# Layer 2 of a graph network with a state-space scan: rotated column order, a bias in three bf16 parts, and half of the state products on GpSimd

## The chip, the core and the metric

One core of a Trainium2 chip runs the whole program: TensorE (PE in the rows; its weight loads are PEld), VectorE (DVE), ScalarE (ACT), GpSimd (POOL), and SyncE (SP), which issues every DMA. The metric is the device time of one execution in microseconds. The kernel before took 3132.63 us, the median of 3 runs (3131.97 to 3135.61).

## The reference, cut to what matters

```python
h = jnp.maximum(_layernorm(x, axis=-1), 0.0)
x = x + _L0_gnn_ref(h, adj, L0_gnn_W, L0_gnn_B)   # where(adj < 1, exp(-2 (1/adj - 1)^2), 0) @ (h W + B)
h = jnp.maximum(_layernorm(x, axis=-1), 0.0)
x = x + _L1_gnn_ref(h, adj, ...)
# _L1_gnn_ref:
h = jax.nn.relu(adj @ x @ gcn_w + gcn_b)
h = (h - mu) * lax.rsqrt(var + EPS) * ln_g + ln_b
xz = h @ w_in                       # xc and z, 256 channels each
u = silu(causal convolution of xc with 4 taps + conv_b)
dbc = u @ w_xp                      # dt (8), B (16), C (16)
dt = softplus(dbc[:, :8] @ w_dt + b_dt)
hst = exp(dt * A) * hst + dt * B * u        # scan over the 8192 rows, 16 states a channel
y = (sum over the states of hst * C + u * D_skip) * silu(z)
out = y @ w_out
```

x is 8192 x 128 and adj is 8192 x 8192, all in fp32; the adjacency is read once for each of the two layers.

## The kernel before, in words

**Layer 1** (up to about 1500 us) walks over 16 groups of 512 rows and, in a group, over 16 steps of 512 columns. It is not changed. In groups 1 to 15 it stores the transposed block of every fourth step (k % 4 == 2) in `rows_turned`, so that layer 2 can read it ready-made.

**Layer 2** walks over the same 16 groups and 16 steps a group. In a *plain* step SP loads 512 x 512 of adj into one of four slots (L899), PE transposes it in four banks' worth of 4 transposes each (b = 0 to 3, L1283), ACT copies each bank to `whole` (L1126), and PE multiplies the 4 blocks of the step before with `h2` into the accumulator (L1302). In a *raw* step SP loads the stored block (L897), and there is neither a transposition nor a copy. Raw are steps 2, 6, 10 and 14 of groups 1 to 15.

Beside the product of group g run two more stages, step by step in the same loop:

- **prep(g)** finishes group g-1. In step 1 ACT copies the accumulator to `at` (L1021); in step 2 PE multiplies with gcn_w and adds the bias, a product of a row of ones with the bias row in fp32 (L1314, L1315); layer norm follows in steps 2 to 4 (ACT L1032 and L1042, DVE L1151 to L1162); PE transposes in step 5 (L1324) and multiplies with w_in in steps 6 to 9 (L1331). In steps 7 and 8 (on DVE at the end of steps 6 and 7) the convolution is three chained DVE operations for each half (L1172), which ACT's exp (L1006) waits for. u comes in step 9, B and C in step 10, dt in steps 12 to 15 (L1202).
- **items(g)** is the scan for group g-2, an item for each of the 16 states. ACT makes `da` (L1110), DVE scans (L1231, two halves), makes the next item's input `dbu` (L1216, "feed"), and multiplies the states with C (L1240, "weigh"). POOL adds the product to y (L946) and keeps the last state (L947). Where k % 4 == 1 POOL makes the product itself (L938) ahead of its addition. There are two buffers each of `hs` and `hc`, so the scan of item k waits until POOL has kept the state of item k-2.

POOL also multiplies y with sz in step 0 (L987) and starts the next y in step 12 (L993). Each engine runs its own list of instructions in order, and semaphores are all that ties them. Groups 3 to 14 are a loop over pairs of groups (`walk`); groups 0 to 2 and 15 to 18 are written out. Groups 16 and 17 have no product; there POOL makes all products (L957) and PE adds them (L1356).

Of the kernel before, what the change touches and what calls it, by code (L numbers as in the profile page):

```python
# [22 lines left out]
BF16 = mybir.dt.bfloat16  # L23
# [3 lines left out]
P = 128  # L27
# [25 lines left out]
QUAD = 4  # L53
POOL_ITEM = 1
# [5 lines left out]
RAWS = K // KEEP  # L60


def raw(g, k):

    return k % KEEP == KEPT and not (isinstance(g, int) and g == 0)


def raw_no(g, k):

    return RAWS * (g - 1) + (k + KEEP - 1 - KEPT) // KEEP  # L70


def plain_no(g, k):

    if isinstance(g, int) and g == 0:
        return k
    return K + (K - RAWS) * (g - 1) + k - (k + KEEP - 1 - KEPT) // KEEP
# [556 lines left out]
def parameters(nc, both, sem, gcn_w, gcn_b, ln_g, ln_b, w_in, conv_w, conv_b, w_xp, w_dt, b_dt, a_log,  # L634
# [8 lines left out]
    ones_row = sb("ones_row", [1, P])  # L643
# [52 lines left out]
def layer2(nc, ctx, sem, adj, p, out, h2, adj_slot, ident, done, last_steps, rows_turned):  # L696
# [11 lines left out]
    ones_row = p["ones_row"]  # L708
# [62 lines left out]
    def by_pool(k):  # L771

        return k % QUAD == POOL_ITEM

    def products(g, k):

        return (K - K // QUAD) * (g - 2) + k - (k + QUAD - 1 - POOL_ITEM) // QUAD
# [10 lines left out]
    kept_rows = adj_slot[:, KEPT].rearrange("p r c -> p (r c)")  # L788
# [3 lines left out]
    at_ready = sem("at_ready")  # L792
    gcn_ps = sem("gcn_ps")
# [78 lines left out]
    def sync(sp):  # L872
        def spread(g, par, quad):

            if tail(g) and (g > G or quad > 1):
                after(sp, tail_ready, K * (g - G) + QUAD * (quad - 1))
            else:
                after(sp, hc_ready, products(g, QUAD * (quad - 1)))
            for part in range(2):
# [5 lines left out]
        def body(g, par):  # L885
            for k in range(K):
                if product_in(g):

                    if isinstance(g, int) and K * g + k < SLOTS:
                        sp.wait_ge(done["turned"], 2 * (K * G + k - SLOTS + 1))  # L890
                    elif raw(g, k):
                        sp.wait_ge(mm_done, K * g + k - SLOTS + 1)
                    else:
                        back = 3 if isinstance(g, int) and (g == 0 or g == 1 and k < KEPT) else 2
                        sp.wait_ge(turned, JB * (plain_no(g, k) - back))
                    if raw(g, k):
                        sp.dma_start(kept_rows, rows_turned[g, k // KEEP]).then_inc(adj_here[k % SLOTS], 16)  # L897
                    else:
                        sp.dma_start(adj_slot[:, k % SLOTS], adj_v[g, :, :, k * CW:(k + 1) * CW]  # L899
# [29 lines left out]
    def gpsimd(pool):  # L929
        def add_item(g, par, k):  # L930
# [3 lines left out]
            if by_pool(k):  # L934
# [4 lines left out]
                pool.wait_ge(pool_hc, K // QUAD * (g - 2) + k // QUAD + 1)  # L939
# [61 lines left out]
    def scalar(act):  # L1001
# [138 lines left out]
    def vector(dve):  # L1140
# [3 lines left out]
        nc.vector.tensor_scalar(a_sb[:, :, :], a_sb[:, :, :], -1.0, None, ALU.mult).then_inc(a_ready, 1)  # L1144

# [126 lines left out]
    def tensor(pe):  # L1272
# [3 lines left out]
        def turn(g, k, b):  # L1276
            n = JB * plain_no(g, k) + b
# [9 lines left out]
        def multiply(g, k, b):  # L1287
# [18 lines left out]
        def prep(g, par, k):  # L1306


            if k == 2:
                pe.wait_ge(at_ready, g)  # L1310
                after(pe, dt_arg, H * (g - 1))
                for r in range(RB):
                    part = misc[:, r * D:(r + 1) * D]
                    nc.tensor.matmul(part, ones_row[:, :], gcn_b_row[:, :], start=True, stop=False)  # L1314
# [60 lines left out]
        def body(g, par):  # L1375
# [102 lines left out]
```

## Time and profile before

| what | value |
|---|---|
| median of 3 runs | 3132.63 us (3131.97 to 3135.61) |
| the profiled execution's own time | 3130.01 us |
| its span on the core | 3128.2 us |
| mean granted TensorE clock | 0.974 of full |
| busy in the span: PE, DVE, ACT, POOL | 2950.8, 2741.5, 2456.7, 1289.4 us |
| PE products of layer 2 from `whole` (L1302) | 1568 records, 740.9 us |
| POOL additions to y (L946) | 224, mean 2361 ns |
| DVE products of the states with C (L1240) | 168, mean 1288 ns |

The span is the time from the first to the last instruction of the profiled execution; 1.8 us of that execution lie around it. An fp32 product has two records on PE. In a timeline row, the third number in square brackets at the end is the idle time of the engine before the row, with what ended it; rows of equal instructions in a row are merged (x8). Where "start to start" is said, it is the difference of two rows' starts, since an engine's records overlap by about 0.1 us.

### The profile page before, as it was taken

The page shows a single profiled execution, that of the slowest core. Times are in us where ns is not written, and L with a number is a line of the kernel's source. Part 1 is how long each engine was busy: PE and PEld are TensorE (multiplying, and loading weights), DVE is VectorE, ACT ScalarE, POOL GpSimd, SP SyncE. Part 2 cuts the span into 40 slices and gives each one's busy share as a digit, 9 for nine tenths or more (in the row PEclk, how much of TensorE's full clock was granted, in tenths as well). Part 3 has the DMA queues.
Part 4 walks back from the last instruction along what each step waited for, and adds up shares of the span by engine and source line. Part 5 has one row for each costly group of instructions (what it writes and reads, how often), then busy time and mean ns, then how long its engine had stood idle before and what let it go on. Part 6 is the DMA issues. An engine that isn't in the chain of part 4 may idle for free.

```text
span 3128.2 us, 40518 instructions
## 1 busy us (share of the span) xinstructions
PE 2950.8 (94%) x12544; PEld 1711.4 (55%) x12544; DVE 2741.5 (88%) x2216; ACT 2456.7 (79%) x2784; POOL 1289.4 (41%) x928
## 2 busy tenths in 40 slices
PE   4999999999999999999999999999999999999865
PEld 3655555555555555555655555555555555555422
DVE  7999999999999999996018999998999989999987
ACT  5899999999999999997457666776767677666642
POOL 2421212222222212222004566665666656566645
PEclk7999999999999999999999999999999999999987
DMA  7488778888787778775667777876777867777531
GB/s 229 155 253 238 241 231 259 246 246 244 239 248 238 239 235 260 237 246 181 192 216 278 292 277 259 313 273 247 289 268 282 291 255 285 266 276 286 207 115 64
DMA packets 315100, 758.29 MB, mean 242 GB/s; under 512 B 14825, under 2 KB 49138, under 8 KB 283250
## 3 DMA queue, kind: packets, MB, share of 16 engines
q1 hardware_dynamic: 314994, 757.20, 73.0%
q14 instruction: 78, 0.64, 0.1%
q8 instruction: 28, 0.46, 0.1%
HBM read 684.79 MB, written 72.35 MB: 242 GB/s over the span
## 4 chain that ended last, share of the span: by engine, by line
ACT 28%; PE 27%; issue 23%; DVE 15%; DMA 2%; POOL 2%; SPq 1%; DVEq 1%; ACTq 0%; POOLq 0%
PE ps_layer L1302 14%; ACT edge L390 9%; ACT edge L384 9%; DVE hs L1231 6%; PE ps_layer L1283 6%; ACT edge L371 5%; ACT edge L378 3%; DMA adj_slot<-in_adj_dram 2%; PE ps_layer L601 2%; DVE hc L1240 1%; DVE ps_layer L1216 1%; DVE conv L1172 1%; PE ps_layer L589 1%; PE ps_layer L1331 1%; POOL whole L957 1%
## 5 line engine op out<-in xcount | busy, mean ns | idle before, releaser
L601 PE MATMUL ps_layer<-edge,msg 128*128 128x512 f32 x2048 | 920.2, 592 | 1.4 <-DVE msg L447 1.4
L1302 PE MATMUL ps_layer<-whole,h 128*128 128x512 f32 x1568 | 740.9, 603 | 0.0
L946 POOL TENSOR_TENSOR y<-y,hc 128x1024 f32<-128x1024 f32 x224 | 528.8, 2361 | 508.9 <-DVE hc L1240 500.1
L1126 ACT ACTIVATE whole<-ps_layer 128x512 f32<-128x512 f32 x784 | 424.4, 594 | 327.4 <-PE ps_layer L1283 304.0
L484 DVE SCALAR_TENSOR_TENSOR edge<-edge 128x2048 f32<-128x2048 f32 x256 | 601.0, 2347 | 75.5 <-ACT edge L390 73.9
L1231 DVE TENSOR_TENSOR_SCAN hs<-da,state,ps_layer 128x512 f32<-128x512 f32 x512 | 626.3, 1264 | 23.9 <-ACT da L1110 8.8
L589 PEld LDWEIGHTS ps_layer<-ident,adj_slot 128*128 128x128 f32 x4096 | 459.7, 142 | 244.7 <-ACT edge L384 131.9
L589 PE MATMUL ps_layer<-ident,adj_slot 128*128 128x128 f32 x4096 | 518.0, 279 | 76.6 <-DVE adj_slot L454 46.7
L601 PEld LDWEIGHTS ps_layer<-edge,msg 128*128 128x128 f32 x2048 | 369.7, 190 | 372.2 <-issue 370.4
L371 ACT ACTIVATE edge<-edge 128x2048 f32<-128x2048 f32 x256 | 493.3, 1927 | 1.9 <-DVE edge L484 1.9
L1283 PEld LDWEIGHTS ps_layer<-ident,adj_slot 128*128 128x128 f32 x3136 | 368.1, 142 | 230.1 <-issue 193.9
L390 ACT ACTIVATE edge<-edge 128x2048 f32<-128x2048 f32 x256 | 491.0, 1918 | 2.0
L454 DVE SCALAR_TENSOR_TENSOR adj_slot<-adj_slot 128x2048 f32<-128x2048 f32 x196 | 451.5, 2304 | 25.1 <-DMA adj_slot<-in_adj_dram 24.8
L1283 PE MATMUL ps_layer<-ident,adj_slot 128*128 128x128 f32 x3136 | 413.9, 276 | 26.6 <-ACT whole L1126 26.6
L1110 ACT ACTIVATE da<-dt,a_sb 128x512 f32<-128x512 f32 x512 | 340.9, 720 | 96.1 <-DVE hs L1231 39.5
L1302 PEld LDWEIGHTS ps_layer<-whole,h 128*128 128x128 f32 x1568 | 278.2, 193 | 251.5 <-issue 200.4
L384 ACT ACTIVATE edge<-ps_layer 128x1024 f32<-128x1024 f32 x392 | 380.4, 1026 | 34.3 <-PE ps_layer L589 30.3
L119 POOL TENSOR_TENSOR mean<-stats 128x4 f32<-128x4 f32 x16 | 32.8, 2048 | 814.4 <-DVE stats L503 814.4
L1216 DVE TENSOR_TENSOR ps_layer<-ps_layer,bc_sb 128x1024 f32<-128x1024 f32 x256 | 315.5, 1232 | 16.9 <-DVE ps_layer L1207 2.3
L1302 PE MATMUL ps_layer<-adj_slot,h 128*128 128x512 f32 x480 | 225.8, 593 | 0.0
L1240 DVE TENSOR_TENSOR hc<-hs,bc_sb 128x1024 f32<-128x1024 f32 x168 | 216.4, 1288 | 6.5 <-DVE conv L1172 6.2
L1356 PE MATMUL ps_layer<-whole,ident 128*128 128x512 f32 x128 | 86.0, 808 | 64.2 <-POOL whole L957 64.2
(112 smaller groups left out, 2349.6 us busy)
## 6 DMA issues: line engine op xcount, KB each, us to landing
adj_slot<-in_adj_dram SPq DMA_DIRECT2D x452, 1024.0 KB, 7.6
bc_sb<-bc_rows SPq DMA_DIRECT2D x128, 1024.0 KB, 7.0
rows_turned<-stage SPq DMA_DIRECT2D x60, 1024.0 KB, 9.0
adj_slot<-rows_turned SPq DMA_DIRECT2D x60, 1024.0 KB, 4.9
x_both<-in_x_dram SPq DMA_DIRECT2D x16, 256.0 KB, 8.4
out_dram<-x_both SPq DMA_DIRECT2D x16, 256.0 KB, 2.5
og<-out_dram SPq DMA_DIRECT2D x16, 256.0 KB, 5.1
out_dram<-og SPq DMA_DIRECT2D x16, 256.0 KB, 10.4
```

The source lines that it names most:

```text
L371: nc.scalar.activation(e, e, ACT.Exp, scale=-2.0, bias=-2.0).then_inc(edge_ready, 1)
L384: nc.scalar.activation(edge[:, k % EDGES, s * 2 * BANK:(s + 1) * 2 * BANK], slot_of(g, k, s), ACT.Ln, bias=TINY).then_inc(ln_done, 1)
L390: nc.scalar.activation(e, e, ACT.Exp, scale=-1.0).then_inc(recip_done, 1)
L454: nc.vector.scalar_tensor_tensor(out=a, in0=a, scalar=1.0, in1=a, op0=ALU.is_lt, op1=ALU.mult).then_inc(masked, 1)
L484: nc.vector.scalar_tensor_tensor(out=e, in0=e, scalar=2.0, in1=e, op0=ALU.subtract, op1=ALU.mult).then_inc(expo_done, 1)
L589: ins = nc.tensor.transpose(slot_of(g, k, s)[:, b * GR + r * P:b * GR + (r + 1) * P], adj_slot[:, k % SLOTS, r, (2 * s + b) * P:(2 * s + b ...
L601: ins = nc.tensor.matmul(acc, msg[:, j, :], edge[:, k % EDGES, b * GR:(b + 1) * GR], start=(j == 0), stop=(j == N // P - 1))
L946: nc.gpsimd.tensor_tensor(v, v, hc[:, k % 2], ALU.add).then_inc(y_added, 1)
L1126: nc.scalar.activation(whole[:, k % 2, b, :], bank(b % 2), ACT.Identity).then_inc(kept, 1)
L1231: nc.vector.tensor_tensor_scan(hs[:, b, h, :], da[:, k % RATES, h, :], dbu[:, h, :], state[:, k, h:h + 1], ALU.mult, ALU.add).then_inc(sca ...
L1283: ins = nc.tensor.transpose(bank(b % 2)[:, r * P:(r + 1) * P], adj_slot[:, k % SLOTS, r, b * P:(b + 1) * P], ident[:, :])
L1302: ins = nc.tensor.matmul(acc, h2[:, j, :], rows, start=first, stop=last)
```

## The change

There are three edits, and only layer 2 computes differently in order or place.

1. **Rotated columns.** In groups 1 to 15 step k works on column (k + 2) % 16. The stored blocks are the same ones, so the raw steps are now 0, 4, 8 and 12. The stored block goes to the slot of its step, SP's wait for a free slot follows what lay in it before, and ACT's wait on the multiplications is left out in raw steps.
2. **Bias in bf16.** The bias row is split on DVE into three bf16 parts that add up to it, once at the start of layer 2; three small DMAs put them on three partitions, and the product that adds the bias is 3 x 128 by 3 x 128 in bf16.
3. **Every second product on POOL.** `by_pool` is k % 2 == 1, so POOL makes the product for 8 items of 16 in place of 4, and DVE for 8 in place of 12. SP, which refills the buffer of B and C, now waits for POOL's products as well.

```diff
+PARTS = 3
+POOL_EACH = 2
 POOL_ITEM = 1
+KEPT_STEPS = tuple(range(KEPT, K, KEEP))
+RAWS = len(KEPT_STEPS)
...
+def column(g, k):
+
+    return k if isinstance(g, int) and g == 0 else (k + KEPT) % K
...
+def raw_at(g, k):
+
+    if k < 0 and isinstance(g, int):
+        g -= 1
+    return raw(g, column(g, k % K))
...
     def by_pool(k):
 
-        return k % QUAD == POOL_ITEM
+        return k % POOL_EACH == POOL_ITEM
...
                 after(sp, hc_ready, products(g, QUAD * (quad - 1)))
+                sp.sem_inc(bc_settled, 1)
+                after(sp, pool_hc, K // POOL_EACH * (g - 2) + QUAD // POOL_EACH * (quad - 1))
...
-                    elif raw(g, k):
+                    elif raw_at(g, k - SLOTS):
                         sp.wait_ge(mm_done, K * g + k - SLOTS + 1)
...
+                    if raw(g, c):
+                        sp.dma_start(kept_rows[k % SLOTS], rows_turned[g, c // KEEP]
+                                     ).then_inc(adj_here[k % SLOTS], 16)
                     else:
-                        sp.dma_start(adj_slot[:, k % SLOTS], adj_v[g, :, :, k * CW:(k + 1) * CW]
+                        sp.dma_start(adj_slot[:, k % SLOTS], adj_v[g, :, :, c * CW:(c + 1) * CW]
...
-                pool.wait_ge(pool_hc, K // QUAD * (g - 2) + k // QUAD + 1)
+                pool.wait_ge(pool_hc, K // POOL_EACH * (g - 2) + k // POOL_EACH + 1)
...
-                    after(act, mm_done, K * g + k - 1)
+                    if not raw(g, column(g, k)):
+                        after(act, mm_done, K * g + k - 1)
                 for b in range(JB):
-                    if product_in(g) and not raw(g, k):
-                        act.wait_ge(turned, JB * plain_no(g, k) + b + 1)
+                    if product_in(g) and not raw(g, column(g, k)):
+                        act.wait_ge(turned, JB * plain2_no(g, k) + b + 1)
...
-                    nc.tensor.matmul(part, ones_row[:, :], gcn_b_row[:, :], start=True, stop=False)
+                    nc.tensor.matmul(part, ones_rows[:, :], gcn_b_rows[:, :], start=True, stop=False)
```

**POOL, items 6 to 8 of the loop's first group, before.** y<-y,hc is the addition, hc<-hs,bc_sb the product, and ISA and REGISTER_ALU rows set up a wait.

```order
L941 REGISTER_ALU
L946 TENSOR_TENSOR y<-y,hc 128x1024 [waits y_added,hc_ready]
L947 COPY state<-hs 128x2
L941 REGISTER_ALU
L943 REGISTER_ALU [waits hc_ready]
L946 TENSOR_TENSOR y<-y,hc 128x1024 [waits y_added]
```

The same place after.

```order
L982 REGISTER_ALU
L987 TENSOR_TENSOR y<-y,hc 128x1024 [waits y_added,hc_ready]
L988 COPY state<-hs 128x2
L976 ISA
L979 TENSOR_TENSOR hc<-hs,bc_sb 128x1024 [waits y_added,bc_here1,scanned]
L984 REGISTER_ALU [waits pool_hc]
```

Item 7 has its product on POOL now, directly ahead of its addition, and it starts as soon as the scan of item 7 is done.

**DVE, step 7 of the loop's first group, before:** the feed of item 8, the second half's convolution (three operations, each waiting for the one before), and the weigh of item 7.

```order
L1216 TENSOR_TENSOR ps_layer<-ps_layer,bc_sb 128x1024 [waits scanned]
L1167 REGISTER_ALU
L1172 SCALAR_TENSOR_TENSOR conv<-xc,conv_w_sb,conv 128x512 [waits dt_ready,hist_ready,xz_ready]
L94 REGISTER_ALU
L1172 SCALAR_TENSOR_TENSOR conv<-xc,conv_w_sb,conv 128x512 [waits v_own2]
L94 REGISTER_ALU
L1172 SCALAR_TENSOR_TENSOR conv<-xc,conv_w_sb,conv 128x512 [waits v_own2]
L1179 REGISTER_ALU
L1240 TENSOR_TENSOR hc<-hs,bc_sb 128x1024 [waits conv_done,y_added,scanned]
```

The same place after.

```order
L1265 TENSOR_TENSOR ps_layer<-ps_layer,bc_sb 128x1024 [waits scanned]
L1216 REGISTER_ALU
L1221 SCALAR_TENSOR_TENSOR conv<-xc,conv_w_sb,conv 128x512 [waits dt_ready,hist_ready,xz_ready]
L116 REGISTER_ALU
L1221 SCALAR_TENSOR_TENSOR conv<-xc,conv_w_sb,conv 128x512 [waits v_own2]
L116 REGISTER_ALU
L1221 SCALAR_TENSOR_TENSOR conv<-xc,conv_w_sb,conv 128x512 [waits v_own2]
L1228 REGISTER_ALU
L1276 REGISTER_ALU [waits conv_done,state_kept]
```

The weigh behind the convolution is gone; the convolution itself stands where it stood.

**PE, the top of the loop, before:** step 0 of group 3 is plain.

```order
L83 ISA [waits adj2_here0]
L1283 MATMUL ps_layer<-ident,adj_slot 128x128 [waits kept2]
L1283 MATMUL ps_layer<-ident,adj_slot 128x128 x3
L1283 MATMUL ps_layer<-ident,adj_slot 128x128 [waits kept2]
L1283 MATMUL ps_layer<-ident,adj_slot 128x128 x3
L1300 ISA
L1302 MATMUL ps_layer<-whole,h 128x512 [waits kept2]
```

The same place after.

```order
L1352 MATMUL ps_layer<-whole,h 128x512 [waits kept2]
L1350 REGISTER_ALU
L1352 MATMUL ps_layer<-whole,h 128x512 [waits kept2]
L1350 REGISTER_ALU
L1352 MATMUL ps_layer<-whole,h 128x512 [waits kept2]
L1350 REGISTER_ALU
L1352 MATMUL ps_layer<-whole,h 128x512 [waits kept2]
L1328 ISA
L105 ISA [waits adj2_here1]
L1332 MATMUL ps_layer<-ident,adj_slot 128x128 [waits kept2]
```

Step 0 has only the four multiplications of the last step of the group before, and the first transpositions are those of step 1.

## Rows read from the trace of the kernel before

**Rows 1.** PE waits, 1520 to 3010: engine, line, waited for: total, times, longest.

```profile
PE ps_layer L1283 <- ACT whole L1126: 26.3, 6, 5.6
```

**Rows 2.** Busy by stretch: PE, PEld, DVE, ACT, POOL (x), PEclk, DMA, GB/s.

```profile
1700.00:2700.00 1000.00, 974.12 (x3976) 551.73 (x3975) 937.69 (x951) 685.88 (x1170) 619.19 (x431) 0.98 0.76 276
```

**Rows 3.** PE timeline: start, us, line, tiles, count, idle before.

```profile
1927.47 1.97 PE L1283 MATMUL ps_layer<-ident,adj_slot 128*128 128x128 f32 x8 [5.44 <-ACT whole L1126]
...
1939.14 0.48 PE L1314 MATMUL ps_layer<-gcn_b_row,ones_row 1*128 1x128 f32 x2
1939.55 0.49 PE L1315 MATMUL ps_layer<-gcn_w_sb,at 128*128 128x128 f32 x2
...
2028.67 0.48 PE L1314 MATMUL ps_layer<-gcn_b_row,ones_row 1*128 1x128 f32 x2
...
2113.84 1.97 PE L1283 MATMUL ps_layer<-ident,adj_slot 128*128 128x128 f32 x8 [5.16 <-ACT whole L1126]
```

**Rows 4.** ACT timeline, loop turn before group 5.

```profile
1926.82 1.09 ACT L1126 ACTIVATE whole<-ps_layer 128x512 f32<-128x512 f32 x2 [4.89 <-issue]
```

**Rows 5.** Busy by stretch again, just behind that turn.

```profile
1928.00:1930.00 2.00, 2.00 (x8) 1.57 (x7) 0.75 (x1) 2.00 (x4) 2.00 (x1) 0.50 0.02 4
```

**Rows 6.** PE timeline, group 6, step 9.

```profile
2067.77 1.04 PE L1283 MATMUL ps_layer<-ident,adj_slot 128*128 128x128 f32 x8
2068.65 1.88 PE L1302 MATMUL ps_layer<-whole,h 128*128 128x512 f32 x4
2070.37 1.02 PE L1331 MATMUL ps_layer<-at,w_in_sb 128*128 128x512 f32 x2
2071.22 1.04 PE L1283 MATMUL ps_layer<-ident,adj_slot 128*128 128x128 f32 x8
```

**Rows 7.** ACT timeline, group 6, steps 8 and 9.

```profile
2068.38 0.63 ACT L1006 ACTIVATE sig<-conv 128x512 f32<-128x512 f32 x1 [0.99 <-DVE conv L1172]
...
2070.01 1.07 ACT L1126 ACTIVATE whole<-ps_layer 128x512 f32<-128x512 f32 x2
```

**Rows 8.** DVE timeline, group 6, step 7.

```profile
2064.89 1.23 DVE L1216 TENSOR_TENSOR ps_layer<-ps_layer,bc_sb 128x1024 f32<-128x1024 f32 x1
2066.03 2.32 DVE L1172 SCALAR_TENSOR_TENSOR conv<-xc,conv_w_sb,conv 128x512 f32<-128x512 f32 x3
2068.57 1.22 DVE L1240 TENSOR_TENSOR hc<-hs,bc_sb 128x1024 f32<-128x1024 f32 x1 [0.22 <-DVE conv L1172]
```

**Rows 9.** POOL timeline, group 6, item 5.

```profile
2053.92 2.36 POOL L938 TENSOR_TENSOR hc<-hs,bc_sb 128x1024 f32<-128x1024 f32 x1
2056.43 2.37 POOL L946 TENSOR_TENSOR y<-y,hc 128x1024 f32<-128x1024 f32 x1 [0.16 <-POOL hc L938]
```

**Rows 10.** DVE, POOL timelines; by tile conv, 2985 to 3003: min/median/max ns.

```profile
1748.96 2.52 DVE L1240 TENSOR_TENSOR hc<-hs,bc_sb 128x1024 f32<-128x1024 f32 x1
...
1748.04 2.36 POOL L987 TENSOR_TENSOR y<-y,sz 128x1024 f32<-128x1024 f32 x1
...
2989.07 2.36 POOL L957 TENSOR_TENSOR whole<-hs,bc_sb 128x1024 f32<-128x1024 f32 x1 [1.54 <-DVE hs L1231]
2991.37 0.65 POOL L959 COPY state<-hs 128x2 f32<-128x2 f32 x1
...
L1172 DVE SCALAR_TENSOR_TENSOR conv<-xc,conv_w_sb,conv x6: 751/752/1715, 2990.3 to 3000.1; 128x512 f32<-128x512 f32 x6
```

**Rows 11.** ACT, then PE timeline, group 6, steps 4 and 5.

```profile
2044.87 1.65 ACT L1042 ACTIVATE hn<-hn,work,root 128x128 f32<-128x128 f32 x4
...
2048.37 0.60 PE L1324 MATMUL ps_layer<-ident,hn 128*128 128x128 f32 x4
```

**Rows 12.** DVE timeline, group 5 (just after a loop turn), step 7.

```profile
1973.25 2.31 DVE L1172 SCALAR_TENSOR_TENSOR conv<-xc,conv_w_sb,conv 128x512 f32<-128x512 f32 x3
```

**Rows 13.** DMA issues, 2005.5 to 2008; by line L899, 1700 to 2700.

```profile
adj_slot<-in_adj_dram SPq DMA_DIRECT2D x1, 1024.0 KB, 9.7
...
DMA to landing us min/median/max: 6.1/9.0/13.1
```

More of the change, by code:

```diff
@@ L59 @@
 KEPT = 2
-RAWS = K // KEEP
+KEPT_STEPS = tuple(range(KEPT, K, KEEP))
+RAWS = len(KEPT_STEPS)
 def raw(g, k):
-    return k % KEEP == KEPT and not (isinstance(g, int) and g == 0)
+    return k in KEPT_STEPS and not (isinstance(g, int) and g == 0)
 def raw_no(g, k):
-    return RAWS * (g - 1) + (k + KEEP - 1 - KEPT) // KEEP
+    return RAWS * (g - 1) + sum(step < k for step in KEPT_STEPS)
 def plain_no(g, k):
@@ L76, in plain_no, with plain2_no @@
         return k
-    return K + (K - RAWS) * (g - 1) + k - (k + KEEP - 1 - KEPT) // KEEP
+    return K + (K - RAWS) * (g - 1) + k - sum(step < k for step in KEPT_STEPS)
+def column(g, k):
+    return k if isinstance(g, int) and g == 0 else (k + KEPT) % K
+def plain2_no(g, k):
+    if isinstance(g, int) and g == 0:
+        return k
+    return K + (K - RAWS) * (g - 1) + sum(column(g, step) not in KEPT_STEPS for step in range(k))
+def raw_at(g, k):
+    if k < 0 and isinstance(g, int):
+        g -= 1
+    return raw(g, column(g, k % K))
 def after(eng, sem, count):
@@ L787, in layer2 @@
     adj_here = [sem(f"adj2_here{i}") for i in range(SLOTS)]
-    kept_rows = adj_slot[:, KEPT].rearrange("p r c -> p (r c)")
+    kept_rows = [adj_slot[:, slot].rearrange("p r c -> p (r c)") for slot in range(SLOTS)]
+    slot_free = sem("slot_free")
     turned = sem("turned2")
@@ L887, in body @@
                 if product_in(g):
+                    c = column(g, k)
                     if isinstance(g, int) and K * g + k < SLOTS:
                         sp.wait_ge(done["turned"], 2 * (K * G + k - SLOTS + 1))
-                    elif raw(g, k):
+                    elif raw_at(g, k - SLOTS):
                         sp.wait_ge(mm_done, K * g + k - SLOTS + 1)
                     else:
[L894 to L897, printed above, removed]
+                        since = sum(not raw_at(g, step) for step in range(k - SLOTS + 1, k))
+                        sp.wait_ge(turned, JB * (plain2_no(g, k) - since))
+                    if not isinstance(g, int) and c == 0:
+                        sp.sem_inc(slot_free, 1)
+                    if raw(g, c):
+                        sp.dma_start(kept_rows[k % SLOTS], rows_turned[g, c // KEEP]
+                                     ).then_inc(adj_here[k % SLOTS], 16)
                     else:
-                        sp.dma_start(adj_slot[:, k % SLOTS], adj_v[g, :, :, k * CW:(k + 1) * CW]
+                        sp.dma_start(adj_slot[:, k % SLOTS], adj_v[g, :, :, c * CW:(c + 1) * CW]
                                      ).then_inc(adj_here[k % SLOTS], 16)
@@ L917, in body @@
                     last_steps["keep"](sp)
+                if isinstance(g, int) and (g, k) == (0, K // 2):
+                    sp.wait_ge(b_part, PARTS)
+                    for n in range(PARTS):
+                        sp.dma_start(gcn_b_rows[n:n + 1, :], gcn_b_parts[:, n, :]).then_inc(b_rows, 16)
                 if k == ROWS_AT + 2 and final_in(g + 1):
@@ L1276, in turn @@
         def turn(g, k, b):
[L1277 removed]
+            n = JB * plain2_no(g, k) + b
             if b == 0:
@@ L1380, in body @@
                 for b in range(JB):
-                    if product_in(g) and not raw(g, k):
+                    if product_in(g) and not raw(g, column(g, k)):
                         turn(g, k, b)
```

36 lines of the change are left out of this document (27 added, 9 removed).

## The prediction

> **What bounds the kernel now.** I read the waits of PE first, then the busy time by stretch, then the timelines of single steps. In layer 2 PE is the engine that the others follow. Its only long waits before the tail are 26.3 us, 6 times, for ACT's copies [rows 1], and over 1000 us in the middle it is busy for 974 of them [rows 2]. The reader is to see that DVE is close behind with 938. A group without a loop turn takes 89.53 us (2028.67 less 1939.14 [rows 3]), and PE has no wait in it.
>
> Five of PE's six waits, all but 0.4 of the 26.3 us, stand at the five turns of the loop over pairs of groups. ACT starts its next body 4.89 us late, for nothing that the profile shows ("issue") [rows 4], and PE idles 5.44 and 5.16 us [rows 3]. Behind such an idle time the granted clock is 0.50, that is 1.2 of 2.4 GHz [rows 5], and eight transpositions take 1.97 us [rows 3] in place of 1.04 [rows 6]. A pair of groups takes 186.37 us (2113.84 less 1927.47 [rows 3]), so a turn costs 186.37 - 2 x 89.53 = 7.3 us, of which some 2.1 are the clock.
>
> So the change can gain where PE has less to do (bias) and at the turns. DVE's load matters only where PE waits in the end for something that DVE made. The third edit is to be judged there, and by what the extra POOL work does to DVE.
>
> **Bias: a gain.** A bias product takes 0.41 us from start to start (1939.55 less 1939.14 [rows 3]), and there are four in a group. No row shows a bf16 product. The nearest is the 128 x 128 transposition: eight in 0.88 us (2068.65 less 2067.77 [rows 6]), 0.11 each. The bounds are 0.41 (nothing gained) and 0 (all of it); I take 0.11, since both move 128 columns in one record. That is 4 x 0.30 = 1.2 us a group, 16 x 1.2 = 19.2 us; the bounds are 0 and 26. Splitting the bias is a few operations on 128 numbers and three tiny DMAs at the start of layer 2, where DVE has nothing else to do: nothing.
>
> **Rotation: a small gain, and PE comes earlier.** The number of steps of each kind stays. At a turn PE can now do 1.72 us more (two products, 2070.37 less 2068.65 [rows 6]) before it needs ACT, but it then needs ACT's copy of the accumulator. That stands behind two da operations (1.3 us) in ACT's list, where before the first half of an eviction (0.5 us) was enough. I take 0.4 us a turn, 5 x 0.4 = 2 us; the bounds are -1 and +1.7 a turn. More matters elsewhere. A raw step lacks two turn pairs, 2 x 0.88 = 1.76 us. At step 9 PE has had three raw steps (0, 4, 8) where it had two (2, 6). With the bias it arrives 1.76 + 1.2 = 2.96 us earlier in its group, and so at step 5 (0 and 4 against 2).
>
> **Half of the products on POOL: a loss.** DVE loses 4 x 1.22 us a group [rows 8], which by itself is worth nothing on PE. Before step 9 two of the four products (items 15 and 3) are gone: with 1.14 from start to start, as the feed of the same shape has (2066.03 less 2064.89 [rows 8]), DVE is 2.28 us earlier there.
>
> Against it stands the port that DVE and POOL share. The weigh at 1748.96 took 2.52 us in place of 1.22, and it ended some 1.2 us after POOL's y times sz (1748.04 + 2.36) [rows 10]. So DVE waited for POOL to finish. In the tail the first operation of a convolution took 1.715 us in place of 0.752 while POOL's product ran, and POOL's copy, begun at 2991.37, took 0.65 us [rows 10]: it waited in turn for DVE's operation and went in between the first and the second. Both operations that were hit read two tiles of SBUF.
>
> The Trainium skill (SBUF — State Buffer, "Who interferes with whom") has a rule that speaks against this change: a VectorE instruction with two SBUF inputs and a GpSimd instruction that reads SBUF exclude each other, and the second one is blocked until the first has finished. By that rule, the trace agrees, and the sum comes out as below; by the view that work moved off DVE is simply gone it would be 45 us lower.
>
> Now step 7, where DVE makes the second half of the convolution. Before, item 7 was DVE's and POOL had nothing at that time. Now POOL's product of item 7 begins as the scan ends and lasts 2.36 us, and its addition follows in 0.16 us and lasts 2.37 [rows 9]. The convolution is due 1.2 us after the scan (the feed lies between), so it waits 1.2 us. Its first operation runs 0.75 us. The addition, which asks for the port meanwhile, goes in before the second, and that waits 2.34 us more. The convolution's end is 3.5 us later than without the collision.
>
> Behind it ACT waits: it did 0.99 us already [rows 7], then makes exp and ln and only then evicts the bank that PE needs for its second turn pair of step 9. In group 6 that first eviction ended at 2070.01 + 0.54 = 2070.55, and PE wanted it at 2071.22 [rows 6, 7]: 0.67 us to spare. After: -0.67 + 2.96 (PE earlier) - 2.28 (DVE earlier) + 1.2 + 2.34 = 3.55 us of new idle time. In step 0 the weigh of item 0 meets y times sz, which POOL now reaches later, behind its product and addition of item 15: 1.3 us more, as at 1748.96 [rows 10]. Together 4.85 us a group.
>
> A part of it shows in step 5 already: ACT's hn ended at 2044.87 + 1.65 = 2046.52 and PE took it at 2048.37 [rows 11], 1.85 us to spare; after, -1.85 + 2.96 - 1.14 + 1.3 = 1.3 us idle. It is contained in the 4.85, since PE then reaches step 9 later by as much.
>
> Behind a turn DVE is ahead. In group 5 the convolution ended at 1973.25 + 2.31 = 1975.56 [rows 12]. PE's turn pair stood 89.53 before 2071.22, at 1981.69. ACT's exp to first eviction takes 2.17 us (2070.55 less 2068.38), so 3.96 us were to spare. After: 1.2 + 2.34 + 0.88 (PE's shorter way from w_in's first product) = 4.42, an idle time of 0.5. I take 1.0, since the first half can meet an addition too; the bounds are 0 and 2.4. This goes for the five groups behind a turn and for group 2, the first with items; 4.85 goes for the other 8 of the 14.
>
> **The clock.** An idle time of 5 us lowered it and cost 2.1 us. No row shows what one of 3.55 us does, so I take half, 1.05, in the 8 groups: 8.4 us; the bounds are 0 and 14 x 2.1 = 29.
>
> **Sum.** 8 x 4.85 + 6 x 1.0 - 19.2 - 2 + 8.4 = +32 us on the profiled execution's own 3130.0 (3128.2 of span and 1.8 around it): 3162. The median lies 2.6 above that execution, so **3164.6, say 3164**. The tail (groups 16 and 17) has all products on POOL before and after, and I leave it.
>
> **Rivals.**
>
> *The addition does not get in between.* If DVE's chained operations keep the port, or POOL is late, 2.34 us fall away in 8 groups (18.7) and the 6.0 and the 8.4 with them. That gives 3164 - 33 = 3131, no change. For it: the copy that went in between was a short one. Against: it did go in between twice, by the tail's rows [rows 10].
>
> *DVE's relief wins.* If the collisions are rare, PE has its bias gain of 19.2 and 2 at the turns, and the 0.67 to spare pays what is left of the earlier PE (2.96 - 2.28): 3132.6 - 21 = 3111, faster. For it: DVE's load is 94% of PE's stretch [rows 2], and it loses 5 us a group. Against: POOL is then busy for (619 + 11 x 9.4) / 1000, over 70% of the time, and step 7 has its product by construction.
>
> *The transfer for step 1 is late.* Step 0 is now short and its load waits for the products of step 12, so four transfers leave within 2 us: the stored block, two for B and C, and that of step 1. In the present order the last of three landed after 9.7 us, and the longest of all took 13.1 [rows 13]. By the step lengths it leaves 8.5 us before the group and is needed 3.4 after it, 11.9 in all. With one more megabyte ahead I get 9.7 + 2.5 = 12.2: 0.3 us late, up to 1.2 for 13.1. Times 14 that is 4 to 17 us. With the clock falling at every new stall (20 us more) the time is 3164 + 11 + 20 = 3195.
>
> *The bias product gains nothing* (bf16 between fp32 products costs as much): 3164 + 19 = 3183.
>
> **How the numbers follow.** The forecast has 0.60, the first rival 0.13, the second 0.12, the late transfer with the clock 0.11, the bias 0.04. The range 3118 to 3202 leaves out half of the second rival and the worst of the third. The forecast's own range is 3142 to 3190. A measurement of this kernel tells 0.2% (6 us) from no change. Faster by more has the second rival and a share of the first, 0.12 + 0.03 = 0.15; within 0.2% another part of the first and the forecast's edge, 0.09; slower has 0.76.
>
> **What would show it.** Right: PE idles for ACT's copy in step 9 of most groups, 2 to 5 us; one of the three convolution operations of step 7 takes about 2 us and another over 3, and ACT's exp waits longer for them; POOL's L938 group has twice its count; a bias product takes some 0.1 us; the raw steps are 0, 4, 8 and 12. Wrong: convolution operations that keep 752 ns, or a group shorter than 89.5 us. PE waits for a DMA in step 1 would speak for the transfer, and a bias record of 0.4 us for the last rival.

## The result and the profile after

The changed kernel takes 3191.93 us (3190.60 to 3194.42, 4 runs), the kernel before 3134.12 us (3131.97 to 3137.65, 4 runs) beside it. The ratio is 1.0184, 95% interval 1.0168 to 1.0199: slower by 58 us. That lies in the range of 3118 to 3202, but 28 us above the forecast of 3164, so nearly half of the loss was not in the sum. The span of the profiled execution is 3190.9 us (3128.2 before).

Line numbers of the kernel after are higher. L1332 is the transposition, L1352 the multiplication from `whole`, L1366 the bias product, L1376 the transposition of hn, L1168 and L1083 are ACT's copy to `whole` and its hn, L979 and L987 are POOL's product and addition, L1221 is the convolution, L1265 the feed, L1289 the weigh. In the kernels of the experiments the same lines stand a few lines lower or higher.

PE's waits after, 1520 to 3010 us (engine, tile, line, what it waited for: total us, times, longest); the view answers to [rows 1]:

```profile
PE ps_layer L1376 <- ACT hn L1083: 39.9, 13, 4.5
PE ps_layer L1332 <- ACT whole L1168: 31.6, 25, 2.9
PE ps_layer L1352 <- ACT at L1062: 17.3, 5, 3.8
PE ps_layer L1332 <- DMA adj_slot<-in_adj_dram: 2.3, 4, 1.0
```

Where PE waited for ACT almost only at the loop turns, it now waits for ACT in three places. PE waits for hn in step 5 of 13 groups, for the copy in step 9, and at the turns for `at` (L1062).

PE's busy time by stretch, from the first bias product of group 1 to that of group 16 (stretch, its length, PE busy with its records, PE clock, DMA share, GB/s): before, and then after.

```profile
1575.30:2965.70 1390.40, 1353.95 (x5509) 0.98 0.75 271
```

```profile
1575.90:3032.20 1456.30, 1356.68 (x5457) 0.98 0.72 259
```

The 15 groups take 65.9 us more. PE's idle time grew from 36.5 to 99.6 us, by 63.2. Its busy time grew by 2.7, although the bias product became cheaper, so PE also ran at the lower clock for longer.

DVE's groups of instructions by shape, 1520 to 3010 us (line, operation, tiles, shapes, count | busy us, mean ns | idle before). Before:

```profile
L1172 DVE SCALAR_TENSOR_TENSOR conv<-xc,conv_w_sb,conv 128x512 f32<-128x512 f32 x96 | 74.0, 771 | 22.9 <-ACT xc L1062 20.6
...
L146 DVE TENSOR_TENSOR work<-root 128x4 f32<-128x4 f32 x16 | 3.5, 220 | 8.3 <-ACT root L1038 8.3
...
L148 DVE TENSOR_SCALAR work<-work 128x4 f32<-128x4 f32 x16 | 2.7, 170 | 0.5
```

After:

```profile
L1265 DVE TENSOR_TENSOR ps_layer<-ps_layer,bc_sb 128x1024 f32<-128x1024 f32 x223 | 274.8, 1232 | 13.3 <-DVE ps_layer L1256 2.3 <-DMA bc_sb<-bc_rows 0.8
...
L1221 DVE SCALAR_TENSOR_TENSOR conv<-xc,conv_w_sb,conv 128x512 f32<-128x512 f32 x90 | 110.8, 1231 | 23.8 <-ACT xc L1103 21.5
L170 DVE TENSOR_SCALAR work<-work 128x4 f32<-128x4 f32 x15 | 31.9, 2126 | 0.5
...
L168 DVE TENSOR_TENSOR work<-root 128x4 f32<-128x4 f32 x15 | 18.8, 1256 | 2.8 <-ACT root L1079 2.8
```

The convolution's operations went from 771 to 1231 ns on average. That was forecast. Two operations on 128 x 4 numbers went from 220 to 1256 and from 170 to 2126 ns. That was not. They are the first and the third step of the root's refinement in the layer norm (`newton_steps`). The feed, which reads one tile of PSUM and one of SBUF, takes 1232 ns on average, as before (1.23 us in [rows 8]).

DVE, then POOL, in step 4 of group 9:

```profile
2359.77 1.23 DVE L1265 TENSOR_TENSOR ps_layer<-ps_layer,bc_sb 128x1024 f32<-128x1024 f32 x1
2360.91 1.35 DVE L168 TENSOR_TENSOR work<-root 128x4 f32<-128x4 f32 x1
2362.30 0.16 DVE L169 TENSOR_TENSOR work<-work,var 128x4 f32<-128x4 f32 x1
2362.49 2.28 DVE L170 TENSOR_SCALAR work<-work 128x4 f32<-128x4 f32 x1
...
2365.00 0.16 DVE L1211 SCALAR_TENSOR_TENSOR work<-mean,root 128x4 f32<-128x4 f32 x1
...
2359.90 2.34 POOL L979 TENSOR_TENSOR hc<-hs,bc_sb 128x1024 f32<-128x1024 f32 x1
2362.40 2.35 POOL L987 TENSOR_TENSOR y<-y,hc 128x1024 f32<-128x1024 f32 x1 [0.16 <-POOL hc L979]
```

POOL's product of item 3 starts at 2359.90 and ends at 2362.24 (2359.90 + 2.34). DVE's L168, begun at 2360.91, ends with it. L169 gets through in the gap of 0.16 us before the addition. L170 then lasts as long as the addition, until 2364.77. The chain takes 3.3 us longer, ACT's hn hangs on it, and PE takes hn next. Before, item 3 was weighed by DVE behind this chain, and POOL stood idle while the chain ran. In group 6 of the kernel before ACT's hn starts at 2044.87 [rows 11], and POOL's next instruction only at 2046.14:

```profile
2046.14 2.37 POOL L946 TENSOR_TENSOR y<-y,hc 128x1024 f32<-128x1024 f32 x1 [3.21 <-DVE hc L1240]
```

The collision in step 7 of the same group, by tile conv (count: min/median/max ns):

```profile
L1221 DVE SCALAR_TENSOR_TENSOR conv<-xc,conv_w_sb,conv x3: 752/1882/2719, 2385.2 to 2389.9; 128x512 f32<-128x512 f32 x3
```

What ACT and PE did behind it, by the timelines:

```profile
2390.66 0.63 ACT L1047 ACTIVATE sig<-conv 128x512 f32<-128x512 f32 x1 [5.13 <-DVE conv L1221]
...
2392.92 1.14 PE L1332 MATMUL ps_layer<-ident,adj_slot 128*128 128x128 f32 x8 [2.85 <-ACT whole L1168]
```

The first operation (1.88 us, from 2385.2) waited for the end of POOL's product (2384.19 to 2386.54), the second (2.72 us, from 2387.1) for the addition that went in between (2386.70 to 2389.29), and the third had its 0.75. ACT's exp waited 5.13 us for them, and PE 2.85 us in step 9 where it had no wait in a group without a turn.

### The profile page after: what moved, and what is told of

Same layout as the page of the kernel before. It is cut to its first block, busy times and chain, and to the rows that moved or that the text cites. A ratio compares the mean times of both kernels' runs of the same rounds, so it can differ in the third digit from the quotient of the medians.

```text
span 3190.9 us, 40332 instructions
## 1 busy us (share of the span) xinstructions
PE 2948.9 (92%) x12480; PEld 1703.3 (53%) x12480; DVE 2790.6 (87%) x2165; ACT 2452.6 (77%) x2784; POOL 1420.2 (45%) x984
## 4 chain that ended last, share of the span: by engine, by line
issue 41%; ACT 25%; POOL 16%; PE 9%; DVE 4%; DMA 2%; SPq 1%; POOLq 0%; ACTq 0%; DVEq 0%
ACT edge L412 9%; ACT edge L406 8%; POOL hc L979 8%; POOL y L987 4%; ACT edge L393 4%; ACT edge L400 3%; PE ps_layer L1352 3%; DMA adj_slot<-in_adj_dram 2%; PE ps_layer L623 2%; PE ps_layer L1332 1%; POOL state L988 1%; POOL y L1034 1%; PE ps_layer L611 1%; DVE edge L506 1%; DVE adj_slot L476 1%
## 5 line engine op out<-in xcount | busy, mean ns | idle before, releaser
L987 POOL TENSOR_TENSOR y<-y,hc 128x1024 f32<-128x1024 f32 x224 | 543.1, 2425 | 437.1 <-DVE hc L1289 420.0
L1352 PE MATMUL ps_layer<-whole,h 128*128 128x512 f32 x1568 | 724.0, 594 | 0.0
L1168 ACT ACTIVATE whole<-ps_layer 128x512 f32<-128x512 f32 x784 | 424.7, 593 | 338.9 <-PE ps_layer L1332 337.4
L611 PE MATMUL ps_layer<-ident,adj_slot 128*128 128x128 f32 x4096 | 520.2, 280 | 76.2 <-DVE adj_slot L476 47.3
L1332 PEld LDWEIGHTS ps_layer<-ident,adj_slot 128*128 128x128 f32 x3136 | 368.9, 143 | 242.0 <-issue 174.7
L1332 PE MATMUL ps_layer<-ident,adj_slot 128*128 128x128 f32 x3136 | 421.3, 278 | 34.4 <-ACT whole L1168 31.9
L1352 PEld LDWEIGHTS ps_layer<-whole,h 128*128 128x128 f32 x1568 | 275.6, 190 | 250.0 <-issue 203.4
L1265 DVE TENSOR_TENSOR ps_layer<-ps_layer,bc_sb 128x1024 f32<-128x1024 f32 x256 | 315.5, 1233 | 17.6 <-DVE ps_layer L1256 2.3
L979 POOL TENSOR_TENSOR hc<-hs,bc_sb 128x1024 f32<-128x1024 f32 x112 | 264.3, 2359 | 3.4 <-DVE hs L1280 2.6
L1352 PE MATMUL ps_layer<-adj_slot,h 128*128 128x512 f32 x480 | 240.6, 626 | 17.3 <-ACT at L1062 17.3
L1289 DVE TENSOR_TENSOR hc<-hs,bc_sb 128x1024 f32<-128x1024 f32 x112 | 161.5, 1442 | 3.1 <-DVE conv L1221 3.1
```

The lines of the kernel that those rows point to most:

```text
L611: ins = nc.tensor.transpose(slot_of(g, k, s)[:, b * GR + r * P:b * GR + (r + 1) * P], adj_slot[:, k % SLOTS, r, (2 * s + b) * P:(2 * s + b ...
L979: nc.gpsimd.tensor_tensor(hc[:, k % 2], hs[:, k % 2], row_of(k, 1), ALU.mult).then_inc(pool_hc, 1)
L987: nc.gpsimd.tensor_tensor(v, v, hc[:, k % 2], ALU.add).then_inc(y_added, 1)
L1332: ins = nc.tensor.transpose(bank(b % 2)[:, r * P:(r + 1) * P], adj_slot[:, k % SLOTS, r, b * P:(b + 1) * P], ident[:, :])
L1352: ins = nc.tensor.matmul(acc, h2[:, c * JB + b, :], rows, start=first, stop=last)
```

## The experiments

Times are medians. Each ratio is to the kernel before, timed beside the experiment on the same chip (3133.06 to 3135.94 us); in brackets is the 95% interval.

**1. The third edit taken back (e1_items4), and alone (e2_pool_only).** `by_pool` and the counts read their items from a tuple; the wait of SP for POOL's products stays.

```diff
-        return k % POOL_EACH == POOL_ITEM
+        return k in POOL_ITEMS
```

Here `POOL_ITEMS` is (1, 5, 9, 13).

> The changed kernel with GpSimd's products back at items 1, 5, 9 and 13; the rotated order and the bf16 bias stay. Theory P (the loss is GpSimd's products of items 3 and 7 meeting VectorE's chained operations: the normalisation's root in step 4 and the convolution in step 7): the root operations are back at 0.16 us, the convolution operations at 0.75 us, no wait of PE for hn over 1 us, and the bias gains about 1.0 us in 16 groups: 3110 to 3120 us. Rival R (the rotated order by itself brings PE too early to steps 5 and 9 and costs at the loop turns): PE keeps waits for ACT there, 3140 us or more.

Measured: 3116.52 us, ratio 0.9946 [0.9930, 0.9963], as theory P has it. So the first two edits gain 18 us, and the third costs 75 on top of them. DVE's groups in this kernel, and PE's wait in step 5, 1520 to 3010 us:

```profile
L1226 DVE SCALAR_TENSOR_TENSOR conv<-xc,conv_w_sb,conv 128x512 f32<-128x512 f32 x96 | 73.8, 769 | 21.5 <-ACT xc L1108 19.3
...
L167 DVE TENSOR_TENSOR work<-root 128x4 f32<-128x4 f32 x16 | 3.5, 217 | 2.8 <-ACT root L1084 2.8
...
L169 DVE TENSOR_SCALAR work<-work 128x4 f32<-128x4 f32 x16 | 2.7, 170 | 0.6
```

```profile
PE ps_layer L1381 <- DVE og L1309: 8.5, 8, 1.5
```

Convolution and root are back at 769, 217 and 170 ns. PE has a wait of up to 1.5 us left in step 5, for og (an addition to the output rows of an earlier group), which DVE makes behind the root chain.

> The kernel before with the third edit alone: GpSimd's products at the odd items, the old column order and the fp32 bias. Theory P: the same collisions (root operations 1.3 and 2.3 us, the second half's convolution over 5 us in all). Where PE waits in the end, the chain over VectorE sets the group, so bias and order save nothing: nearly the changed kernel's time, 3175 to 3192 us. Rival S (the edits' costs add up): the third edit costs the 58 us plus the 18 to 20 that bias and order gain, 3205 to 3215 us.

Measured: 3199.80 us, 1.0207 [1.0190, 1.0224]. It lies between the two expectations, so neither is right. Alone the third edit costs 65 us. With it in place the first two gain 8 us instead of 18. The reason is a wait: by the view of the kernel's stretches that follows below for e1_items4, PE's idle time in the 15 groups is 87.3 us in e2_pool_only and 99.6 in the changed kernel, 12.3 us more with the first two edits.

PE's busy time by stretch in e1_items4, first bias product of group 1 to that of group 16:

```profile
1575.50:2953.40 1377.90, 1335.84 (x5457) 0.99 0.75 274
```

Idle time is 42.1 us here and 99.6 in the changed kernel; busy time is 1335.84 and 1356.68. The same instructions run on PE in both, so the third edit costs 57.5 us of waiting in these groups, and the 20.8 us of longer busy time are put down to the lower clock.

**2. Two products back on DVE (e3_not37), or all eight on POOL but two of them later (e4_held37).** The first is `POOL_ITEMS = (1, 5, 9, 11, 13, 15)`. The second is the changed kernel with

```diff
                 after(pool, y_added, m - 1)
+                if k == 3 and prep_in(g):
+                    pool.wait_ge(mean_root, g)
+                if k == 7 and prep_in(g):
+                    pool.wait_ge(conv_done, H * g)
                 nc.gpsimd.tensor_tensor(hc[:, k % 2], hs[:, k % 2], row_of(k, 1), ALU.mult)
```

> The changed kernel with VectorE making the products of items 3 and 7; GpSimd makes those of 1, 5, 9, 11, 13 and 15. Theory P: the two collisions that PE waits for are gone although GpSimd still has six products of 16: within 5 us of the kernel with four (3110 to 3122 us). Rival N (what counts is how many products GpSimd makes, anywhere): halfway between four and eight, some 3150 us.

> The changed kernel with all eight products on GpSimd, but that of item 3 starts only when VectorE's root chain of step 4 is done, and that of item 7 only when the convolution of step 7 is done. Theory P: the work on GpSimd is the same and the collisions are gone: root operations 0.16 us, convolution operations 0.75 us, 3105 to 3125 us. Rival N (GpSimd's amount of work, or a late y or state, costs): as slow as the changed kernel or slower, 3185 us or more, with VectorE waiting for the state of item 3 or 7.

Measured: 3116.12 us, 0.9942 [0.9925, 0.9958], for e3_not37, and 3117.68 us, 0.9952 [0.9935, 0.9969], for e4_held37. Both meet theory P. The amount of work on POOL costs nothing that can be measured. The moment at which two of the products run makes up all of the 75 us, within the intervals. Collisions that nobody waits for stay and cost nothing. In e4_held37, by DVE's groups, 1520 to 3010 us:

```profile
L1293 DVE TENSOR_TENSOR hc<-hs,bc_sb 128x1024 f32<-128x1024 f32 x112 | 171.9, 1535 | 3.1 <-DVE conv L1225 3.1
...
L1244 DVE TENSOR_TENSOR sz<-zr,sig 128x1024 f32<-128x1024 f32 x16 | 35.5, 2217 | 16.2 <-ACT sig L1059 16.0
```

The weigh has 1535 ns where the kernel before has 1288, sz 2217 where it has 1215, and the time is that of the kernel with four products. Convolution and root are back at 769, 217 and 170 ns.

**3. One collision at a time (e5_not3, e6_not7).** `POOL_ITEMS` without 3, and without 7.

> The changed kernel with VectorE making the product of item 3, GpSimd those of 1, 5, 7, 9, 11, 13 and 15. Theory A (two collisions of nearly equal size: in step 4 the root's operations lose 1.1 + 2.1 = 3.2 us a group, in step 7 the convolution loses 3.1): about half of the 75 us between the changed kernel and the one without both, 3150 to 3160 us. Rival B (the forecast's account: the convolution is all of it, the root chain is swallowed by time to spare): hardly better than the changed kernel, 3180 us or more.

> The changed kernel with VectorE making the product of item 7, GpSimd those of 1, 3, 5, 9, 11, 13 and 15. Theory A (two collisions of nearly equal size): 3145 to 3160 us, with PE's waits for hn in step 5 still there and none over 1.5 us for the copy in step 9. Rival B (the convolution is all of it): within 10 us of the kernel without both, 3126 us or less.

Measured: 3174.37 us, 1.0124 [1.0107, 1.0140], without item 3, and 3151.28 us, 1.0049 [1.0032, 1.0066], without item 7. Without item 3 neither theory holds: the time lies 14 us above theory A and 6 below rival B. Without item 7 theory A holds, in the time and in the waits: PE waits for hn in step 5, and for the copy in step 9 never longer than 0.4 us. Beside the kernel without both (3116.12) the root chain alone costs 35 us and the convolution alone 58; together they cost 76, not 93. PE's waits in steps 5 and 9, first e5_not3, then e6_not7, 1520 to 3010 us:

```profile
PE ps_layer L1337 <- ACT whole L1173: 43.3, 19, 4.3
...
PE ps_layer L1381 <- DVE og L1309: 7.3, 8, 1.3
```

```profile
PE ps_layer L1381 <- ACT hn L1088: 34.9, 10, 4.3
```

And PE's busy time in the 15 groups, in the same order:

```profile
1576.05:3011.81 1435.76, 1356.35 (x5458) 0.97 0.73 263
```

```profile
1576.94:2993.64 1416.70, 1352.69 (x5457) 0.98 0.73 267
```

These rows say which part does not add up. Against e1_items4 (idle 42.1 us, busy 1335.8) the convolution alone adds 37.3 us of idle time and the root chain alone 21.9, which makes 59.2, and both together add 57.5: the waits add up. The longer busy time does not: it is 20.5 us for the convolution alone, 16.9 for the root chain alone, and 20.8, not 37.4, for both. The same instructions run, so this is put down to the lower clock. Why a second stall in a group adds so little to it is not shown.

**4. The same products at the same time, only the operands elsewhere (e7_moved, e8_psum_root).** Both put the root chain ahead of the feed of item 4. The second also keeps the chain's intermediates in PSUM, with one operation more. In the cut, the first two added lines are in both kernels and the rest in e8_psum_root alone; `dbu` is the PSUM tile of the feed, so there the feed waits for the chain as well.

```diff
+                if k + 1 == ROOT_AT and prep_in(g):
+                    prep(g, par, k + 1, False)
                 if items_in(g) and k + 1 < K:
                     feed(g, k + 1)
...
+                w, r2 = dbu[:, 0, 0:RB], dbu[:, 0, RB:2 * RB]
...
-                nc.vector.scalar_tensor_tensor(out=work[:, :], in0=mean[:, :], scalar=-1.0, in1=root[:, :],
+                nc.vector.scalar_tensor_tensor(out=work[:, :], in0=mean[:, :], scalar=-1.0, in1=r2,
```

> The changed kernel with VectorE's root chain of step 4 ahead of the feed of item 4 and all its operands in SBUF as before; it is the partner of the run with operands in PSUM. Theory P (an operation that takes VectorE's second port waits for GpSimd's whole instruction): the first operation starts before GpSimd's product, the second (two SBUF inputs) waits for the rest of that product, some 2.2 us, and the third or fourth for the addition, some 2.2 us: the chain takes as long as in the changed kernel or 1 us more, 3185 to 3205 us. Rival Q (what hurts is only the place in VectorE's queue, behind the feed): faster than the changed kernel, 3170 us or less.

> The same order as its partner, and GpSimd's eight products untouched, but the root chain keeps its intermediates in PSUM (one operation more, six), so that only its first operation has two SBUF inputs, and that starts before GpSimd's product. Theory P: the operations behind the first keep 0.16 to 0.20 us while GpSimd's product runs, and the collision of step 4 is gone: within 8 us of the kernel without GpSimd's product of item 3. Rival T (GpSimd's running slows any small VectorE operation or its semaphores, wherever the operands lie): as slow as its partner, with operations over 1 us in the chain.

Measured: 3217.38 us, 1.0263 [1.0246, 1.0280], and 3173.63 us, 1.0124 [1.0107, 1.0140]. DVE's timeline in e7_moved and then in e8_psum_root, each with POOL's product that runs beside it:

```profile
2468.89 0.16 DVE L170 TENSOR_TENSOR work<-work,var 128x4 f32<-128x4 f32 x1
2469.09 2.21 DVE L171 TENSOR_SCALAR work<-work 128x4 f32<-128x4 f32 x1
2471.33 0.16 DVE L172 TENSOR_TENSOR root<-root,work 128x4 f32<-128x4 f32 x1
2471.53 2.25 DVE L1212 SCALAR_TENSOR_TENSOR work<-mean,root 128x4 f32<-128x4 f32 x1
...
2468.92 2.35 POOL L980 TENSOR_TENSOR hc<-hs,bc_sb 128x1024 f32<-128x1024 f32 x1
```

```profile
2346.44 0.17 DVE L171 TENSOR_SCALAR ps_layer<-ps_layer 128x4 f32<-128x4 f32 x1
2346.65 0.17 DVE L1214 TENSOR_TENSOR ps_layer<-root,ps_layer 128x4 f32<-128x4 f32 x1
...
2347.04 0.16 DVE L1217 SCALAR_TENSOR_TENSOR work<-mean,ps_layer 128x4 f32<-128x4 f32 x1
...
2346.25 2.36 POOL L980 TENSOR_TENSOR hc<-hs,bc_sb 128x1024 f32<-128x1024 f32 x1
```

With the operands in SBUF the third operation took 2.21 us and the fifth 2.25; the second, expected to be hit, had slipped in ahead of the product (2468.89 against 2468.92). With PSUM the last four (three are shown) ran through in 0.16 to 0.17 us each inside POOL's product (2346.25 to 2348.61), and the kernel is as fast as the one without POOL's product of item 3 (3174.37). Rivals Q and T fall. What decides whether the chain is blocked is where its operands lie. Theory P's time for e7_moved, 3185 to 3205 us, was 12 us too low. The chain's five operations take 4.6 us on average where the changed kernel's take 3.9. Against that kernel PE's idle time in the 15 groups grows by 6.6 us and its busy time by 14.0 (1370.7), and most of the loss is put down to the clock again.

**5. Halves (e11_halves).** POOL's product and addition of items 3 and 7 as two instructions each.

```diff
+                    for h in range(H):
+                        ins = nc.gpsimd.tensor_tensor(hc[:, k % 2, h, :], hs[:, k % 2, h, :], c_row, ALU.mult)
```

> The changed kernel with GpSimd's product and addition of items 3 and 7 each issued as two instructions of half the size (128x512), same data, same place. Theory P (a VectorE operation that needs the pair waits for the GpSimd instruction under way, and the next GpSimd instruction, already queued, gets in between two chained VectorE operations): each of the small chained operations waits for one half of about 1.2 us, so four halves hit four operations where two whole ones hit two; the sum is the same or up to 1.5 us larger a collision: 3188 to 3225 us. Rival H (shorter GpSimd instructions let VectorE in sooner): the chains lose half as much, 3150 to 3172 us.

Measured: 3171.69 us, 1.0122 [1.0106, 1.0139], 20 us faster than the changed kernel. That is in rival H's range and 16 us below theory P's. The rival's mechanism holds for one of the two chains only. DVE in one step 4:

```profile
2347.44 1.19 DVE L169 TENSOR_TENSOR work<-work,var 128x4 f32<-128x4 f32 x1
2348.66 0.17 DVE L170 TENSOR_SCALAR work<-work 128x4 f32<-128x4 f32 x1
2348.87 1.18 DVE L171 TENSOR_TENSOR root<-root,work 128x4 f32<-128x4 f32 x1
2350.09 1.19 DVE L1222 SCALAR_TENSOR_TENSOR work<-mean,root 128x4 f32<-128x4 f32 x1
```

Three operations are held by one half each and take 1.2 us each, 3.6 us in all, in place of 0.5. The chain of tiny operations gains next to nothing, as theory P says: its five operations take 3.8 us on average, and 3.9 in the changed kernel. The convolution's operations of 0.75 us do gain: by group of instructions, 1034 ns instead of 1231, six a group, 1.2 us. In step 7 of the same group, by tile conv:

```profile
L1232 DVE SCALAR_TENSOR_TENSOR conv<-xc,conv_w_sb,conv x3: 795/1640/1644, 2371.3 to 2373.8; 128x512 f32<-128x512 f32 x3
```

Two operations are held for 0.9 us each and the third hardly at all. The three end at 2375.45, and POOL's fourth half only at 2376.59, so it holds none of them back.

**6. The first two edits one by one (e9_bias_only, e10_rotation).** The kernel before with one edit each.

```diff
-                    nc.tensor.matmul(part, ones_row[:, :], gcn_b_row[:, :], start=True, stop=False)
+                    nc.tensor.matmul(part, ones_rows[:, :], gcn_b_rows[:, :], start=True, stop=False)
```

> The kernel before with the second edit alone: the bias as three bf16 parts, old column order, GpSimd's products at items 1, 5, 9 and 13. Theory U (the bias is nearly all of the 18 us that the first two edits gain): four pairs of products in a group at 0.575 us instead of 0.83 give 16 x 1.0 = 16 us, so 3117 to 3120 us. Rival V (bias and order each bring about half, since the shorter bias leaves PE waiting in step 5 or for the next load): 3125 us or more.

Measured: 3113.61 us, 0.9934 [0.9920, 0.9947], 3 us below theory U's range. It is the lowest time here, but the intervals of e1_items4 and e3_not37 overlap with its own.

> The kernel before with the first edit alone: the rotated column order, an fp32 bias, GpSimd's products at items 1, 5, 9 and 13. Theory U: a gain of 1 to 4 us, from the loop turns (PE waits 2.7 to 3.9 us there instead of 5.2), less what the new waits of up to 1.1 us in steps 5 and 9 take: 3130 to 3134 us. Rival V: 3126 us or less. By the view that the earlier PE costs more than the turns give: 3138 us or more.

Measured: 3130.22 us, 0.9987 [0.9978, 0.9996]. That is theory U. The bias brings 20 us and the order 4, but both together 18 (3116.52). The traces show where the order's gain goes: at the turns PE waits 24.4 us in e9_bias_only and 14.2 in e1_items4, but elsewhere in the groups 6.6 and 19.2, as it now reaches step 5 early enough to wait there (8.5 us, experiment 1). The 3 us between the two times themselves lie within their intervals.

## Why the prediction came out as it did

The direction and the mechanism held, and the sum was 28 us short. In the 15 groups the forecast had 42.8 us of new idle time (8 x 4.85 + 6 x 1.0, less 2 at the turns), and 63.2 were measured: 20.4 are missing. It had 10.8 us less of busy time (19.2 less for the bias, 8.4 more for the clock), and 2.7 more were measured, which is 18.1 less for the first two edits and 20.8 more for the clock: 13.5 are missing, 12.4 of them the clock. That is 34 us; 3 came off outside these groups, and the rest is how far the profiled executions lie from the medians. Point by point:

- **The port's rule.** Right, and shown by experiment 4. It was applied to too few operations. The prediction looked at operations on large tiles alone. L170 is a tensor_scalar with a single SBUF input of four elements a partition, and it waited for the whole addition. The Trainium skill (SBUF — State Buffer, "Who interferes with whom") also names copy, cast and tensor_scalar, which can enter a mode that takes both of VectorE's ports and so contend with GpSimd. The trace agrees: L170 took 2.28 us in place of 0.17.
- **Step 4: the step that failed.** "A part of it shows in step 5 already: -1.85 + 2.96 - 1.14 + 1.3 = 1.3 us idle" left out the root chain, which stands in DVE's list just where POOL's product of item 3 now runs. The chain takes 3.3 us longer; 1.3 + 3.3 is 4.6, and 4.43 were measured in group 8. It was put at nothing without a reason.
- **Step 7 and step 9: the size was about right.** Forecast were waits of 1.2 and 2.34 us, 3.5 in all; the three operations took 1.88 + 2.72 + 0.75 = 5.35 us instead of 2.32 [rows 8], 3.0 more. Operations of about 2 us and of over 3 us were expected and 1.88 and 2.72 came. The new idle time in a group without a turn was put at 4.85 us; it is 4.43 + 1.40 + 0.28 = 6.1 in group 8, most of it in step 5 already. e5_not3 is the kernel with this collision and without the missed one, and it bears the term out: in the eight groups of this kind PE waits 39.4 us in steps 5 and 9, and 38.8 were forecast.
- **Behind a turn.** Forecast 1.0 us, bounds 0 to 2.4; measured 0.98 + 2.85 + 0.28 = 4.1 in group 9. In the six groups of this kind it is 24.5 us where 6.0 were forecast, in the other eight 47.0 where 38.8 were, so most of the missing idle time is here. The 3.3 us of the root chain took away what DVE was ahead: in e5_not3, without them, the six groups have 11.2 us.
- **The clock: mis-sized.** Forecast 8.4 us, measured 20.8, within the bounds of 0 and 29. The last rows below show where it is paid. Behind the 4.16 us of idle time that ended at 2463.73, in step 5, the granted clock is 0.50, the 1.2 GHz level. Behind the 2.87 us that ended at 2196.50, in step 9, it is 0.50 too, but behind the 2.85 us that ended at 2392.92, also in step 9, it is 1.00. So such a stall is paid for in some groups and not in others, and what decides it is not shown. The missed root chain is not the reason for the size, as e5_not3 has 20.5 us of longer busy time without it.
- **Bias: about right.** The bf16 product takes 0.15 us from start to start (2348.12 less 2347.97) where the fp32 one took 0.41 [rows 3] and 0.11 was forecast; that is one reading. That makes 64 x 0.26 = 17 us of the forecast 19.2; timed alone the edit gains 20 (17 to 25).
- **Order: right sign.** Forecast 2 us, timed 4 (1 to 7). PE's wait at a turn is 3.5 us on average (17.3 in 5), where it was 5.2.
- **The rivals.** The addition does get in between, so the first falls. DVE's relief is worth nothing that can be measured (e4_held37, with eight products on POOL, is no faster than e1_items4 with four). The late transfer hardly came: four waits, 2.3 us in all, where 4 to 17 were put. The bias gained, so the last falls.

PE's timeline in groups 8, 9 and 10, the rows for these sums (the first bias product of group 9 begins at 2347.97):

```profile
2268.36 1.12 PE L1376 MATMUL ps_layer<-ident,hn 128*128 128x128 f32 x4 [4.43 <-ACT hn L1083]
...
2294.38 1.14 PE L1332 MATMUL ps_layer<-ident,adj_slot 128*128 128x128 f32 x8 [1.40 <-ACT whole L1168]
...
2297.52 1.14 PE L1332 MATMUL ps_layer<-ident,adj_slot 128*128 128x128 f32 x8 [0.28 <-ACT whole L1168]
...
2347.97 0.23 PE L1366 MATMUL ps_layer<-gcn_b_rows,ones_rows 3*128 3x128 bf16 x1
2348.12 0.49 PE L1367 MATMUL ps_layer<-gcn_w_sb,at 128*128 128x128 f32 x2
...
2366.90 0.66 PE L1376 MATMUL ps_layer<-ident,hn 128*128 128x128 f32 x4 [0.98 <-ACT hn L1083]
...
2463.73 1.12 PE L1376 MATMUL ps_layer<-ident,hn 128*128 128x128 f32 x4 [4.16 <-ACT hn L1083]
```

The granted clock behind three stalls:

```profile
2463.70:2466.00 2.30, 2.27 (x11) 0.50 0.69 285
2196.50:2198.80 2.30, 2.30 (x9) 0.50 0.01 4
2392.90:2395.00 2.10, 2.08 (x11) 1.00 0.05 20
```

## What to carry to other kernels

Before work is moved to GpSimd, list every VectorE operation that will run beside it and that reads two SBUF operands, or is a tensor_scalar in SBUF as here, however small: each can be held for a whole GpSimd instruction, and in a chain the next GpSimd instruction gets in between. Only chains that the bounding engine waits for count, so order the GpSimd work behind those chains (two waits were worth 74 us here) or keep the chain's operands in PSUM. Time the edits one by one: here the loss of 75 us of the third edit hid that the bias alone gains 20.

## What was not expected of the hardware

- An operation on 128 x 4 numbers, 0.17 us long by itself, lasts 2.28 us when GpSimd has just begun an instruction of 128 x 1024; with a PSUM operand it does not (0.17 us).
- With each GpSimd instruction cut in two halves, three small chained operations take 1.2 us each, so the chain takes 3.8 us on average where it takes 3.9 with whole instructions; operations of 0.75 us lose less with halves.
- Two collisions in a group cost 35 and 58 us apart and 76 together. The waits add up (37.3 and 21.9 us of idle time apart, 57.5 together), and the time lost to the lower clock does not (20.5 and 16.9 apart, 20.8 together).
- Of two stalls of TensorE of nearly equal length, 2.87 and 2.85 us, one is followed by a granted clock of 0.50 and the other by 1.00.
